# A decoder layer in one kernel: first gelus moved across a block's end, sums and copies in another order

## Chip, cores and metric

The kernel runs on one core of one Trainium2 chip. The metric is the device time of one execution in microseconds (us), the median of several runs.

## What is computed

The reference is one decoder layer with layer norms behind each part, in float32, for 4 batches of 512 positions with 128 features:

```python
x = layernorm(x + self_attention(layernorm(x)))       # 16 heads, relative positions
x = layernorm(x + cross_attention(x, ctx))            # ctx: 4 x 77 x 128, 16 heads of 8
# experts: 8 of them, the two likeliest per position count
gate = softmax(x @ Wg + bg); selected = gate * mask_of_top_2(gate)
selected /= selected.sum(-1) + 1e-8
h = gelu(x @ W1[e] + b1[e])                           # 128 -> 512
y = sum_e (h @ W2[e] + b2[e]) * selected[e]
x = layernorm(x + y)
```

Self attention is not touched by the change.

## The kernel before

There are three blocks of hand-ordered code: `self_attention`, `cross_attention` and `experts`. Within a block each engine has a fixed list of instructions and waits on semaphores; between two blocks all engines meet at a barrier. TensorE's results lie in `psum`, eight banks of 128x512.

*Cross attention, start.* Per batch b the stages are: the self attention's output product, its residual and statistics (`sums(b)` on DVE), the root on ScalarE (`root(b)`), the scaling (`hat(b)`, DVE), a transpose (`turn_x1`), its copy (`x1_T`, ScalarE), and four query products (`queries(b)`). Each query product n is split into a high part (`query_high(n)`, ScalarE, L865) and the stacked sum (`query_stack(n)`, DVE, L1025); `key_band(r)` (L871) spreads the keys. Then come 32 turns of scores, in a pipeline over eight units u per batch: `scores(b, u)` (TensorE, L1174), `shift(b, u)` (DVE: maximum L1035, subtraction L1040), `exp(b, u)` (ScalarE, L881), `turn_probs(b, u)` (TensorE transposes, L1222), `evac(b, u)` (ScalarE copies, L924), `weigh(b, u)` (L1236), `out_T` (L932), `turn_out` (L1246), `norm(b, k)` (DVE, L1077 and L1080). The first turns are woven into the last query products; `turn_probs(0, 0)` waits until all 16 query stacks are done, since it writes banks that they read.

*Cross attention, end.* Per batch: `turn_at2` (L1140), its copy `at2_T` (L959), the output product `cross_out` (L1145), `sums2` (residual L995, statistics L999 and L1004), `root2` (L964), `hat2` (L1009, L1012), `turn_x2` (L1140), two copies `x2_T` (x2T and its high part x2Th, L968 and L969), `low2` (the rest x2Tl, L1115), the gate's `logits` (L1291) and, for expert 0 and batch 0, `first_hidden(ch)` for the chunks 0 and 1 of 4 (L1303).

*Experts.* 32 turns, one per expert and batch; turn k of pair p has four chunks c. TensorE does `hidden(p, k, c)` (L1621: three matmuls of 512 columns into bank c) and `down(p, k-1, c)` (L1640: three matmuls into bank 4 + k mod 4), 24 matmuls a turn. ScalarE applies the gelu twice per chunk, to `hf` (L1470) and to its high part `hh` (L1474); DVE subtracts them (`low`, L1525, writing `hl`), and `add(p, k)` (L1548 and L1552) weights a finished sum with its share and adds it up. `hf` has one buffer per chunk, so the next turn's gelu waits for `low`. On DVE a slot is `low(p, k)` and then `add(p, k-2)`.

*The gate.* ScalarE's exp (L1459) waits for DVE's third gate step; DVE does 25 small linked steps, each waiting for the one before; behind steps 14, 18, 21 and 24 stands one chunk of `low` (`MEANWHILE`). Then `turn_sel` (TensorE, 32 matmul records, L1654) turns the shares, ScalarE copies them (`selS`, L1484), SyncE writes them to DRAM and reads them back spread over all partitions (`share`), and `add(0, 0)` waits for that.

*End.* `turn_sum(b)` (L1684) transposes the sums, DVE takes statistics (L1575) and scales, and the result is stored.

## Time and profile before

| | us |
|---|---|
| median of 3 runs | 730.73 |
| lowest, highest | 723.66, 731.84 |
| the profiled execution's own time | 725.53 |
| its span, first to last instruction | 723.8 |

A timeline row gives start, length, engine, line, operation with the written and the read tiles, how many instructions were merged (x), and in brackets the engine's idle time ahead of it with what ended it. One matmul of float32 operands is recorded as two. A row of windows gives, for a stretch, its length, the busy time of each engine with its instructions, and TensorE's granted clock (1.00 is full speed, 0.50 half). Before the gate's block starts, cross attention takes the span from about 405 to 528; the experts' block takes the rest.

### The profile page before, as it was taken

The page shows a single profiled execution, that of the slowest core. Times are in us where ns is not written, and L with a number is a line of the kernel's source. Part 1 is how long each engine was busy: PE and PEld are TensorE (multiplying, and loading weights), DVE is VectorE, ACT ScalarE, POOL GpSimd, SP SyncE. Part 2 cuts the span into 40 slices and gives each one's busy share as a digit, 9 for nine tenths or more (in the row PEclk, how much of TensorE's full clock was granted, in tenths as well). Part 3 has the DMA queues.
Part 4 walks back from the last instruction along what each step waited for, and adds up shares of the span by engine and source line. Part 5 has one row for each costly group of instructions (what it writes and reads, how often), then busy time and mean ns, then how long its engine had stood idle before and what let it go on. Part 6 is the DMA issues. An engine that isn't in the chain of part 4 may idle for free. (4 is left out here: it accounts for less than half of the span.)

```text
span 723.8 us, 16269 instructions
## 1 busy us (share of the span) xinstructions
PE 665.4 (92%) x5628; PEld 494.1 (68%) x5628; DVE 551.8 (76%) x1351; ACT 563.5 (78%) x875; POOL 345.8 (48%) x344
## 2 busy tenths in 40 slices
PE   4889999999999999999998788999689999999993
PEld 1356666676666766667677546888668888888882
DVE  5667777778777787777887498886765887787877
ACT  3668778788887888878865578998478999999993
POOL 4537766777667776777778413225000332133300
PEclk9989999999999999999999999999869999999997
DMA  3799999999999999999992200000004122122101
GB/s 127 297 376 356 392 389 401 400 386 403 393 394 383 380 393 384 381 393 372 394 376 106 60 1 1 1 0 1 1 1 149 65 83 87 30 87 87 58 0 59
DMA packets 34433, 156.48 MB, mean 216 GB/s; under 512 B 5995, under 2 KB 12447, under 8 KB 16959
## 3 DMA queue, kind: packets, MB, share of 16 engines
q1 hardware_dynamic: 33503, 154.56, 56.2%
q10 hardware_dynamic: 864, 1.05, 0.5%
q8 instruction: 40, 0.66, 0.4%
q14 instruction: 26, 0.21, 0.1%
HBM read 83.04 MB, written 72.56 MB: 215 GB/s over the span
## 5 line engine op out<-in xcount | busy, mean ns | idle before, releaser
L305 POOL TENSOR_SCALAR neg<-neg,nmax 128x512 f32<-128x512 f32 x128 | 214.2, 1674 | 98.0 <-DVE nmax L471 95.0
L471 DVE CUSTOM_DVE_ANT_0 neg<-psum,bd 128x512 f32<-128x512 f32 x256 | 175.4, 689 | 78.3 <-PE psum L624 76.3
L370 ACT ACTIVATE staged<-psum 128x1024 f32<-128x1024 f32 x121 | 124.3, 1027 | 54.6 <-PE psum L610 48.4
L377 ACT ACTIVATE probT<-psum 128x512 f32<-128x512 f32 x256 | 149.8, 597 | 17.2 <-PE psum L632 15.2
L632 PE MATMUL psum<-ident,neg 128*128 128x128 f32 x1024 | 155.3, 274 | 2.5 <-POOL neg L305 2.1
L632 PEld LDWEIGHTS psum<-ident,neg 128*128 128x128 f32 x1024 | 126.6, 141 | 30.6 <-issue 8.0
L624 PE MATMUL psum<-ksz,qus 128*128 128x512 f32 x256 | 135.5, 529 | 0.0
L1525 DVE TENSOR_TENSOR hl<-hf,hh 128x512 fp32r<-128x512 f32 x128 | 93.8, 738 | 37.9 <-ACT hh L1474 35.3
L1470 ACT ACTIVATE hf<-psum,b 128x512 f32<-128x512 f32 x128 | 88.2, 689 | 12.5 <-PE psum L1621 5.5
L1474 ACT ACTIVATE hh<-psum,b 128x512 fp32r<-128x512 f32 x128 | 87.3, 682 | 0.0
L610 PE MATMUL psum<-pos,qvs 32*128 32x512 f32 x256 | 64.6, 509 | 17.3 <-issue 10.6
L624 PEld LDWEIGHTS psum<-ksz,qus 128*128 128x128 f32 x256 | 48.6, 190 | 37.2 <-issue 33.9
L648 PE MATMUL psum<-probT,vz 128*32 128x128 f32 x2048 | 69.2, 276 | 0.7 <-ACT probT L377 0.7
L477 DVE TENSOR_SCALAR neg<-neg,nmax 128x512 f32<-128x512 f32 x128 | 65.5, 512 | 0.0
L1369 POOL COPY b2e<-b 128x1 f32 (+1 forms) x8 | 3.9, 482 | 117.5 <-DVE part L1548 70.2
L648 PEld LDWEIGHTS psum<-probT,vz 128*32 128x32 f32 x2048 | 52.0, 109 | 11.5 <-issue 10.4
L610 PEld LDWEIGHTS psum<-pos,qvs 32*128 32x128 f32 x256 | 24.6, 189 | 47.2 <-issue 35.2
L361 ACT ACTIVATE hi<-psum,biasm,lom 128x512 fp32r<-128x512 f32 x48 | 37.3, 777 | 19.8 <-DVE qvs L450 12.2
L1621 PE MATMUL psum<-x2Th,w1h 128*128 128x512 f32 x126 | 50.3, 399 | 2.0 <-ACT hh L1474 1.6
L1640 PE MATMUL psum<-hh,w2h 128*128 128x512 f32 x128 | 50.8, 397 | 0.0
L1640 PE MATMUL psum<-hl,w2h 128*128 128x512 f32 x128 | 50.1, 392 | 0.0
L1640 PE MATMUL psum<-hh,w2l 128*128 128x512 f32 x128 | 50.1, 391 | 0.0
(169 smaller groups left out, 1080.5 us busy)
## 6 DMA issues: line engine op xcount, KB each, us to landing
bd_rows<-staged SPq DMA_DIRECT2D x64, 1026.0 KB, 6.8
bd<-bd_rows SPq DMA_DIRECT2D x64, 1024.0 KB, 10.0
share<-gate_rows SPq DMA_DIRECT2D x8, 1024.0 KB, 4.7
bd_rows<-staged SPq DMA_DIRECT2D x64, 64.1 KB, 7.6
w<-in_w SPq DMA_DIRECT2D x16, 256.0 KB, 3.0
out<-final SPq DMA_DIRECT2D x4, 256.0 KB, 2.2
wst<-in_wst SPq DMA_DIRECT2D x1, 520.0 KB, 6.8
xr<-in_x SPq DMA_DIRECT2D x2, 256.0 KB, 5.4
```

The costliest lines, as they stand in the source:

```text
L305: pool.tensor_scalar(neg[:, n % NEGS, :], neg[:, n % NEGS, :], nmax[:, n % NEGS:n % NEGS + 1], None, ALU.subtract).then_inc(s_sub, 1)
L370: act.activation(staged[:, 2 * hp:2 * hp + 2, r, 1:ROW], psD, ACT.Copy).then_inc(s_row, 1)
L377: act.activation(probT[:, blk % 2, n % 4, :, :], psT[n % 2].rearrange("p (j i) -> p j i", j=QB), ACT.Exp, scale=-1.0).then_inc(s_exp, 1)
L471: v.tensor_tensor_reduce(neg[:, n % NEGS, :], psA[n % 2], bd[:, h % RING, n % QB, :], -SCALE, HUGE, ALU.add, ALU.min, nmax[:, n % NEGS:n % ...
L610: last = pe.matmul(bank[:, a, :], qvs[band, it % 2, r * P:(r + 1) * P], pos[band, it % HG, :], start=True, stop=True)
L624: pe.matmul(psA[n % 2], qus[:, it % 3, r * P:(r + 1) * P], ksz[:, it % 2, h, :], start=True, stop=True).then_inc(s_ac, 1)
L632: last = pe.transpose(psT[n % 2][:, j * P:(j + 1) * P], neg[:, n % NEGS, j * P:(j + 1) * P], ident[:])
L648: last = pe.matmul(psO[BAND * r:BAND * r + BAND, 0:P], vz[:, it % 2, j, h, :], probT[:, blk % 2, r, j, :], start=j == 0 and h % 2 == 0, st ...
L1470: act.activation(hf[:, c, :], psum[:, c, :], ACT.Gelu_apprx_tanh, bias=w.b1[:, par, c:c + 1]).then_inc(s["gelu"], 1)
L1474: act.activation(hh[:, k % 2, c, :], psum[:, c, :], ACT.Gelu_apprx_tanh, bias=w.b1[:, par, c:c + 1]).then_inc(s["gelu_high"], 1)
L1525: v.tensor_tensor(hl[:, k % 2, c, :], hf[:, c, :], hh[:, k % 2, c, :].bitcast(F32), ALU.subtract).then_inc(s["gelu_low"], 1)
L1640: last = pe.matmul(psum[:, bankY + k % YS, :], parts[0][a][:, par, c, :], parts[1][x][:, k % 2, c, :], start=c == 0 and (a, x) == PASSES[0 ...
```

## The change

- Cross attention's first turns: ScalarE gets a one-column exp behind `root(3)`, by which the Exp table is loaded there; `query_high(13)` stands ahead of `exp(0, 0)` and `query_stack(13)` ahead of `shift(0, 1)`. `turn_probs(0, 0)` waits for 14 stacks, and `weigh(0, 0)` for all 16.
- Its end: on ScalarE `at2_T(1)` and `(2)` stand ahead of `out_T`, `root2(1)` ahead of `at2_T(3)`; on DVE `sums2(1)` ahead of the last `norm`, `hat2(2)` ahead of `low2(0)`; on TensorE `logits(0)` ahead of `turn_x2(1)`.
- Expert 0's turn 0: all four `first_hidden` and all eight gelus (`first_gelu`) are in the cross attention's block, with the Gelu table loaded by a one-column gelu. `hf` and `hh` lie in the memory of `x1` and `q2s`.
- Experts: `turn_sel` stands in the third turn instead of the second; DVE does `low(0, 0)` whole behind gate step 3, and `MEANWHILE` holds chunks of turn 1. The gate's memset is done in the block before.
- End: `add(3, 5)` ahead of the last `low`; the four `down` parts ahead of all `turn_sum`.

ScalarE at cross attention's first turns, before (hi parts `q2h`, bands `k2z`, then the exps of `pr`):

```order
L865 ACTIVATE q2h<-psum,c_negc 128x512 x2
L855 ACTIVATE rstd<-mv,epsc 128x4
L865 ACTIVATE q2h<-psum,c_negc 128x512 x2
L871 ACTIVATE k2z<-k2h,c_negc 128x16x77
L859 ACTIVATE x2T<-psum 128x512
L865 ACTIVATE q2h<-psum,c_negc 128x512
L881 ACT_TABLE_LOAD
L881 ACTIVATE pr<-pr 128x616
L865 ACTIVATE q2h<-psum,c_negc 128x512 x2
L881 ACTIVATE pr<-pr 128x616
L865 ACTIVATE q2h<-psum,c_negc 128x512
```

and the same place now:

```order
L868 ACTIVATE q2h<-psum,c_negc 128x512 x2
L858 ACTIVATE rstd<-mv,epsc 128x4
L913 ACT_TABLE_LOAD
L913 ACTIVATE rstd<-epsc 128x1
L868 ACTIVATE q2h<-psum,c_negc 128x512 x2
L874 ACTIVATE k2z<-k2h,c_negc 128x16x77
L862 ACTIVATE x2T<-psum 128x512
L868 ACTIVATE q2h<-psum,c_negc 128x512 x2
L884 ACTIVATE pr<-pr 128x616
L868 ACTIVATE q2h<-psum,c_negc 128x512
L884 ACTIVATE pr<-pr 128x616
L868 ACTIVATE q2h<-psum,c_negc 128x512
```

The table load moved from behind query 12 to ahead of queries 10 and 11, the last key band and x1's last copy.

ScalarE at cross attention's end and the start of the experts' block, from the last root on, before (the branches are the block's end and the next one's start):

```order
L964 ACTIVATE rstd<-mv,epsc 128x4
L968 ACTIVATE x2T<-psum 128x512
L969 ACTIVATE x2Th<-psum 128x512
L968 ACTIVATE x2T<-psum 128x512
L969 ACTIVATE x2Th<-psum 128x512
L787 UNCONDITIONAL_BRANCH
L1456 UNCONDITIONAL_BRANCH
L1459 ACT_TABLE_LOAD
L1459 ACTIVATE gate_p<-gate_p 128x128
L1470 ACT_TABLE_LOAD
L1470 ACTIVATE hf<-psum,b 128x512
L1474 ACTIVATE hh<-psum,b 128x512
```

and now (the tiles `x` and `q2s` are `hf` and `hh` by their new memory's names):

```order
L968 ACTIVATE rstd<-mv,epsc 128x4
L1000 ACT_TABLE_LOAD
L1000 ACTIVATE gelu_table<-epsc 128x1
L972 ACTIVATE x2T<-psum 128x512
L973 ACTIVATE x2Th<-psum 128x512
L981 ACTIVATE x<-psum,b 128x512
L983 ACTIVATE q2s<-psum,b 128x512
L972 ACTIVATE x2T<-psum 128x512
L973 ACTIVATE x2Th<-psum 128x512
L981 ACTIVATE x<-psum,b 128x512
L983 ACTIVATE q2s<-psum,b 128x512
L981 ACTIVATE x<-psum,b 128x512
```

Four pairs of gelus moved ahead of the block's end; behind them the next block still loads Exp and then Gelu.

DVE at the start of the experts' block, before:

```order
L1538 TENSOR_TENSOR gate_p<-gate_p,gate_m 128x128
L1700 TENSOR_REDUCE gate_m<-gate_p 128x16
L1701 RECIPROCAL gate_m<-gate_m 128x16
L1702 TENSOR_TENSOR gate_p<-gate_p,gate_m 128x128
L1703 COPY gate_left<-gate_p 128x128
```

and now:

```order
L1561 TENSOR_TENSOR gate_p<-gate_p,gate_m 128x128
L1548 TENSOR_TENSOR hl<-x,q2s 128x512 x4
L1724 TENSOR_REDUCE gate_m<-gate_p 128x16
L1725 RECIPROCAL gate_m<-gate_m 128x16
L1726 TENSOR_TENSOR gate_p<-gate_p,gate_m 128x128
L1727 COPY gate_left<-gate_p 128x128
```

The four subtractions of turn 0 came between gate steps 3 and 4.

The diff, cut to its core:

```diff
@@ -71,8 +71,11 @@
...
             x2Tl = lsb("x2Tl", [P, B * S], F32R)
+            q2s = lsb("q2s", [P, B, HG, S], F32R)
             w = ExpertWeights(lsb, sem)
-            cross_attention(nc, t, ident, epsc, attn, xr, c, x2T, x2Th, x2Tl, w, psum)
+            x1 = lsb("x1", [P, NT, D])
+            w.hf, w.hh = x1[:].rearrange("p (c t) d -> p c (t d)", c=HID // P), q2s[:, 0:2, :, :]
+            cross_attention(nc, t, ident, epsc, attn, xr, c, x2T, x2Th, x2Tl, x1, q2s, w, psum)
             experts(nc, t, ident, epsc, x2T, x2Th, x2Tl, w, psum, out)
...
@@ -753,11 +756,10 @@
...
         rstd = sb("rstd2", [P, NT])
-        x1 = sb("x1", [P, NT, D])
+        mx_spare = sb("gelu_table", [P, 1])
         x1T = x2T[:].rearrange("p (b i) -> p b i", b=B)
...
         q2h = sb("q2h", [P, 2, S], F32R)
-        q2s = sb("q2s", [P, B, HG, S], F32R)
         q2w = sb("q2w", [P, 2, HG, P], F32R)
...
@@ -839,6 +841,7 @@
...
                 residual(B - 1)
+                pool.memset(w.selw[:], 0.0).then_inc(w.zeroed, 1)
                 for e in range(2):
...
@@ -907,12 +910,13 @@
...
                 root(3)
+                act.activation(rstd[:, 0:1], epsc[:], ACT.Exp).then_inc(s["warm"], 1)
                 queries_high(10, 11)
...
                 x1_T(3)
-                queries_high(12)
+                queries_high(12, 13)
                 exp(0, 0)
-                queries_high(13, 14)
+                queries_high(14)
                 exp(0, 1)
...
@@ -968,22 +972,37 @@
...
+                def first_gelu(ch):
+                    if ch == 0:
+                        act.wait_ge(w.loaded[0], 48)
+                        act.wait_ge(s["q_tile"], B * T)
+                        act.wait_ge(s["x1bo"], B)
+                    act.wait_ge(w.hidden_ps, ch + 1)
+                    act.activation(w.hf[:, ch, :], psum[:, ch, :], ACT.Gelu_apprx_tanh,
+                                   bias=w.b1[:, 0, ch:ch + 1]).then_inc(w.gelu, 1)
+                    act.activation(w.hh[:, 0, ch, :], psum[:, ch, :], ACT.Gelu_apprx_tanh,
+                                   bias=w.b1[:, 0, ch:ch + 1]).then_inc(w.gelu_high, 1)
+
                 finish(B - 1, CU)
                 at2_T(0)
-                finish(B - 1, CU + 1)
                 at2_T(1)
                 at2_T(2)
+                finish(B - 1, CU + 1)
                 finish(B - 1, CU + 2)
...
                 root2(0)
+                root2(1)
                 at2_T(3)
-                root2(1)
                 x2_T(0)
...
                 root2(3)
+                act.activation(mx_spare[:], epsc[:], ACT.Gelu_apprx_tanh).then_inc(s["warm"], 1)
                 x2_T(2)
+                first_gelu(0)
                 x2_T(3)
+                for ch in range(1, HID // P):
+                    first_gelu(ch)
...
@@ -1064,9 +1083,9 @@
...
                 shift(0, 0)
-                query_stacks(12)
+                query_stacks(12, 13)
                 shift(0, 1)
-                query_stacks(13, 14, 15)
+                query_stacks(14, 15)
...
@@ -1118,15 +1137,15 @@
...
                 sums2(0)
+                sums2(1)
                 for u in range(CU + 3, CU + CLEAD):
                     finish(B - 1, u)
-                sums2(1)
                 hat2(0)
...
                 sums2(3)
+                hat2(2)
                 low2(0)
-                hat2(2)
                 hat2(3)
...
@@ -1214,7 +1233,7 @@
...
                     if first(b) and u == 0:
-                        pe.wait_ge(s["q_stack"], B * HG)
+                        pe.wait_ge(s["q_stack"], B * HG - 2)
                     for a in range(2):
...
@@ -1228,6 +1247,8 @@
...
                         pe.wait_ge(s["v_tile"], 2 * (T * b + k + 1))
+                    if first(b) and u == 0:
+                        pe.wait_ge(s["q_stack"], B * HG)
                     if h == 0 and (k or not first(b)):
...
@@ -1319,8 +1340,8 @@
...
                 turn_x2(0)
+                logits(0)
                 turn_x2(1)
-                logits(0)
                 logits(1)
...
@@ -1328,6 +1349,8 @@
...
                 logits(3)
+                first_hidden(2)
+                first_hidden(3)
...
@@ -1343,8 +1366,10 @@
...
         self.order = sb("order", [P, E])
+        self.selw = sb("gate_sel", [P, NT, BAND])
         self.loaded = [sem("e_w_in0"), sem("e_w_in1")]
         self.consts_in, self.logits, self.hidden_ps = sem("e_consts_in"), sem("e_logits"), sem("e_hidden_ps")
+        self.gelu, self.gelu_high, self.zeroed = sem("e_gelu"), sem("e_gelu_high"), sem("e_gate_zeroed")
         self.high, self.split_done, self.shifts = sem("e_w_high"), sem("e_w_split"), sem("e_b2_column")
...
@@ -1400,8 +1425,7 @@
...
         share = sb("share", [P, 2, B * S])
-        hf = sb("hf", [P, C, S])
-        hh = sb("hh", [P, 2, C, S], F32R)
+        hf, hh = w.hf, w.hh
         hl = sb("hl", [P, 2, C, S], F32R)
...
@@ -1448,7 +1472,6 @@
...
             def _(pool):
-                pool.memset(selw[:], 0.0).then_inc(s["zeroed"], 1)
                 with pool.Fori(1, PAIRS) as p:
...
@@ -1468,21 +1491,21 @@
...
-                hidden(0, 0)
                 hidden(0, 1)
+                hidden(0, 2)
                 act.wait_ge(s["sel_ps"], 1)
                 act.activation(selS[:], psum[:, SEL_BANK, :], ACT.Copy).then_inc(s["selS"], 1)
-                for k in range(2, HEAD):
+                for k in range(3, HEAD):
                     hidden(0, k)
...
@@ -1510,7 +1533,7 @@
...
                     if step[0] in MEANWHILE:
-                        low_chunk(0, 0, MEANWHILE.index(step[0]))
+                        low_chunk(0, 1, MEANWHILE.index(step[0]))
                     v.wait_ge(s["gate_step"], step[0])
...
@@ -1531,11 +1554,12 @@
...
                 v.wait_ge(w.logits, 1)
-                v.wait_ge(s["zeroed"], 1)
+                v.wait_ge(w.zeroed, 1)
                 link(v.tensor_tensor(pr[:], psum[:, 4, 0:NT * E].rearrange("p (t e) -> p t e", e=E),
...
                 link(v.tensor_tensor(pr[:], pr[:], per_tile(m[:]), ALU.subtract))
+                low(0, 0)
                 choose(v, link, s["gate_exp"], pr, left, hit, sel, m, w.order, per_tile, all_tiles)
...
@@ -1558,15 +1582,17 @@
...
-                for k in range(1, HEAD):
+                for k in range(2, HEAD):
                     slot(0, k)
...
                         slot(p + 1, k)
-                for k in range(HEAD, STEPS):
+                for k in range(HEAD, STEPS - 1):
                     slot(PAIRS - 1, k)
+                add(PAIRS - 1, STEPS - 3)
+                low(PAIRS - 1, STEPS - 1)
                 add(PAIRS - 1, STEPS - 2)
...
@@ -1643,9 +1669,6 @@
...
-                for c in range(2, C):
-                    hidden(0, 0, c)
-
                 def turn_sel():
...
@@ -1663,12 +1686,13 @@
...
+                slot(0, 1)
                 for c in range(C):
-                    hidden(0, 1, c)
+                    hidden(0, 2, c)
                     if c == C - 1:
                         turn_sel()
-                    down(0, 0, c)
-                for k in range(2, HEAD):
+                    down(0, 1, c)
+                for k in range(3, HEAD):
                     slot(0, k)
...
@@ -1679,15 +1703,15 @@
...
                     pe.wait_ge(s["acc"], E * B - B + b + 1)
-                    pe.wait_ge(s["gelu_high"], C * (E * B - 1) + b + 1)
+                    pe.wait_ge(w.gelu_high, C * (E * B - 1) + b + 1)
                     for q in range(QB):
...
                     down(PAIRS - 1, STEPS - 1, c)
-                    turn_sum(c) if c < B - 1 else None
-                turn_sum(B - 1)
+                for b in range(B):
+                    turn_sum(b)
...
```

## Rows read from the trace of the kernel before

**Rows 1.** Windows, one stretch of the experts' turns: columns in the first line.

```profile
core 0: us, PE busy (x) PEld busy (x) DVE busy (x) ACT busy (x) POOL busy (x), PEclk, DMA share, GB/s
544.00:706.00 162.00, 162.00 (x716) 134.13 (x715) 125.98 (x176) 150.34 (x238) 35.18 (x30) 1.00 0.21 72
```

**Rows 2.** Timeline, cross attention's first turns: start, length, engine, line, operation, tiles.

```profile
431.41 1.33 ACT L871 ACTIVATE k2z<-k2h,c_negc 128x1232 fp32r<-128x1232 f32 x1
...
434.74 0.69 ACT L865 ACTIVATE q2h<-psum,c_negc 128x512 fp32r<-128x512 f32 x1 [1.50 <-PE psum L1159]
...
435.44 1.28 ACT L881 ACT_TABLE_LOAD   x1
...
436.74 0.72 ACT L881 ACTIVATE pr<-pr 128x616 f32<-128x616 f32 x1
...
439.82 0.69 DVE L1025 SCALAR_TENSOR_TENSOR q2s<-psum,q2h 128x512 fp32r<-128x512 f32 x1 [0.47 <-ACT q2h L865]
...
440.66 1.07 PE L1222 MATMUL psum<-ident,pr 128*77 128x128 f32 x8 [3.11 <-DVE q2s L1025]
...
441.26 0.80 DVE L1040 TENSOR_TENSOR pr<-psum,mx 128x616 f32<-128x616 f32 x1
...
442.91 1.07 ACT L924 ACTIVATE pT<-psum 77x512 f32<-77x512 f32 x2
...
444.03 1.04 PE L1222 MATMUL psum<-ident,pr 128*77 128x128 f32 x8
```

**Rows 3.** Timeline, cross attention's end, up to the barrier.

```profile
506.98 1.08 ACT L959 ACTIVATE attT<-psum 128x512 f32<-128x512 f32 x2
...
509.93 0.26 DVE L1077 RECIPROCAL rin<-psum 128x16 f32<-128x16 f32 x1 [1.82 <-PE psum L1246]
...
516.90 0.66 PE L1140 MATMUL psum<-ident,y 128*128 128x128 f32 x4 [2.48 <-DVE y L1012]
...
520.64 1.11 PE L1140 MATMUL psum<-ident,y 128*128 128x128 f32 x4
...
526.56 1.71 PE L1291 MATMUL psum<-wg,x2T 128*128 128x8 f32 x8
...
528.55 1.28 ACT L1459 ACT_TABLE_LOAD   x1 [1.95 <-PEq L787]
```

**Rows 4.** Windows, the clock ahead of its fall and after its return.

```profile
515.00:517.00 2.00, 0.10 (x1) 0.10 (x2) 1.93 (x12) 0.84 (x3) 0.00 (x0) 1.00 0.00 0
...
538.00:540.00 2.00, 2.00 (x10) 1.66 (x9) 1.91 (x6) 1.65 (x4) 0.00 (x0) 0.98 0.00 0
```

**Rows 5.** Timeline, the gate and the experts' first turns.

```profile
530.60 0.29 DVE L1700 TENSOR_REDUCE gate_m<-gate_p 128x16 f32<-128x128 f32 x1 [0.45 <-ACT gate_p L1459]
...
531.82 0.69 ACT L1470 ACTIVATE hf<-psum,b 128x512 f32<-128x512 f32 x1
...
533.13 0.80 PE L1621 MATMUL psum<-x2Th,w1h 128*128 128x512 f32 x1 [1.64 <-ACT hh L1474]
...
538.95 0.28 DVE L1717 TENSOR_TENSOR gate_sel<-gate_sel,gate_m 128x128 f32<-128x128 f32 x1
...
540.60 2.46 PE L1654 MATMUL psum<-ident,gate_sel 128*32 128x128 f32 x32
...
551.10 0.75 DVE L1548 SCALAR_TENSOR_TENSOR part<-psum,b2e,share 128x512 f32<-128x512 f32 x1 [0.34 <-DMA share<-gate_rows]
...
552.49 1.29 DVE L1525 TENSOR_TENSOR hl<-hf,hh 128x512 fp32r<-128x512 f32 x2
```

**Rows 6.** Timeline, the last sums.

```profile
707.01 0.39 PE L1640 MATMUL psum<-hh,w2h 128*128 128x512 f32 x1
...
709.96 0.66 PE L1684 MATMUL psum<-ident,x2T 128*128 128x128 f32 x4 [0.97 <-DVE x2T L1552]
...
711.21 1.68 DVE L1575 BATCH_NORM_STATS2 st<-psum 128x6 f32<-128x128 f32 x8
...
712.80 0.73 DVE L1548 SCALAR_TENSOR_TENSOR part<-psum,b2e,share 128x512 f32<-128x512 f32 x1
```

More of the change, by code:

```diff
@@ L1410, in experts @@
         shiftc = sb("shift3", [P, NT])
[L1412 removed]
+        names = ["gate_step", "gate_exp", "sel_ps", "selS", "gate_rows", "gelu_low", "out_ps", "weighted",
                  "acc", "accT_ps", "st", "mv", "sq", "rstd", "shift", "final", "final_act", "stored"]
```

15 lines of the change are left out of this document (7 added, 8 removed).

## The prediction

> **What bounds the kernel now.** I read the windows first, then the timeline of four stretches: cross attention's first turns, its end, the gate with the experts' first turns, and the last sums. Over 162 us of the experts' turns TensorE is busy all of the time at full clock, 716 matmuls of 0.226 us [rows 1]. A turn (24 matmuls) is 5.43 us, and nothing in the change makes one shorter. So the kernel has a long bound stretch, and what is changed lies where TensorE waits, ahead of it and behind it. A delay of the first expert's turns reaches the end whole. I call TensorE's start of down(0, 3, 0), the first part of the fourth turn's sum, the hand-over: from there on both kernels should run alike until the last turn.
>
> **Part A, cross attention's first turns.** Now ScalarE's Exp table is loaded behind the fourth query product has come (435.44, 1.28 us), between query_high(12) and exp(0, 0) [rows 2]. The change puts the load and a one-column exp behind root(3), ahead of query_high(10, 11), key_band(3) and x1_T(3). ScalarE has no gap there; all that follows is 1.4 later (1.28 and about 0.1 for the column): key_band(3) at 432.8 instead of 431.41. For it and for x1_T(3) TensorE waits with scores(0, 0) and queries(3), so query_high(12) comes at 436.1 instead of 434.74, and ScalarE's 1.50 of idle time ahead of it [rows 2] stays as long. What the load leaves free behind it brings exp(0, 0) to 437.6 only, since query_high(13) stands ahead of it now; DVE does query_stack(13) before shift(0, 1), so exp(0, 1) waits until 440.0 for its subtraction, query_high(15) follows, and query_stack(15) starts at about 441.3, where it was 439.82. The exact wait lets the first transposes start at about 439.0 instead of 440.66, but ScalarE's evacuation of them stands behind query_high(15), so it comes when it came. DVE's shift(0, 2) is 1.5 late (its subtraction at 442.8, was 441.26); exp(0, 2) then starts at 443.6, the evacuation behind it at 444.25 instead of 442.91, its first half is done at 444.8, and the transposes that stood at 444.03 start at 444.85. TensorE, DVE and ScalarE are then all 0.8 to 0.9 late, and the turns that follow have no gap that gives it back. I take +0.85. Bounds: 0, if the earlier first transposes carry through (0.9 and more of ScalarE's wait would have to be absorbed), and +1.5, if DVE's full delay sets the pace.
>
> On the table switch a page bears. In the trace the exp starts 1.30 after its load [rows 2], so a switch costs the load and nothing more. The Trainium skill (ScalarE: Activation LUTs, What ACT_TABLE_LOAD costs) adds a drain of about 1.38 to each switch, 2.66 in all. By that, an estimate, the early Exp load would cost 1.4 more and the new Gelu load another 0.5, and the sum would be 735.2; I go by the row.
>
> **Part B, cross attention's end.** All times from here on are without A's 0.85. DVE sat idle for 1.82 ahead of norm(3) (509.93) [rows 3]; sums2(1) fills that, since at2_T(1) and (2) no longer wait behind out_T (506.98 before; now about 504.7 to 505.8), and cross_out(1) and (2) end about 1 earlier. norm(3) itself stays at 510.0, and with it the chain over turn_at2(3) and cross_out(3); hat2(0) is 1.9 earlier, but turn_x2(0) waits behind cross_out(3) and gains 0.7. logits(0) now stands ahead of turn_x2(1): two copies (1.1) and 1.7 of logits (1.71 for one batch in rows 3) bring that to 516.5, 0.4 ahead of 516.90. turn_x2(2) comes at 519.5 instead of 520.64. From there to the end of logits(3) the order is that of before, 1.1 earlier: 527.15 instead of 528.27 (526.56 and 1.71). The Gelu load lies at 518.5 to 520.0, ahead of x2_T(2) at 520.65: 0.6 of cover.
> Behind logits(3) the change puts first_hidden(2) and (3): work moved out of the next block, two groups of three matmuls, 1.3 each at half clock, to 529.8. Then ScalarE's last two gelus, each 0.69 (531.82 in rows 5), 1.3 together, and 0.3 of barrier (528.55 less 528.27). The block ends at 531.5 instead of 528.55: +2.95, in which DVE and the gate stand still. Bounds: 2 to 3.8.
>
> **Part C, the gate and the first turns.** T is the new block's start. Before, the chain from gate step 4 to step 25 was 530.60 to 539.23, 8.6 with four low chunks in it [rows 5]. It began 2.05 behind the block's start. Now low(0, 0), four subtractions of 0.69, stands behind step 3: step 4 at T+3.8, step 25 done at T+12.4. ScalarE loads Exp and Gelu again in that time (T+0 to T+3.1), and its gelus of turn 1 begin at T+3.1: covered.
> TensorE: hidden(0, 1, 0) at T, down(0, 0, 0) at T+1.8 when the first low chunk is there, then seven groups. They take 0.68 each at full clock and 1.3 at half. The granted clock was 1.00 while TensorE was nearly idle at 515 to 517, had fallen to half by 520.64 (four transposes 1.11 instead of 0.66 [rows 3]), and was 0.98 only at 538 to 540 [rows 4], behind 4.9 us of work without a gap (from 533.13). With a return some way into the turn the seven groups run partly at half: the turn ends at T+8.2 to T+9.8, I take T+9.0 (all at full clock would be T+6.6). The gate's transposes (32 matmuls, 2.46) now stand one turn later, behind hidden(0, 2, 3): seven groups more, T+13.8, past step 25. Before, they stood at 540.60, T+12.05.
> From their start to DVE's first add, over selS, the rows' way through DRAM and the shares' broadcast, it is 10.5 (540.60 to 551.10, where DVE waited for the DMA) [rows 5]. This is not shortened. Now the add starts at T+24.3; behind it on DVE are 1.39 of the add itself and low(0, 3, 0), 0.7, for which down(0, 3, 0) waits: T+26.4. TensorE would be there at T+13.8+2.46+0.68+5.43+0.68, T+23.0, so it stands still for 3.4 us. Before, low(0, 3, 0) was done at 553.15 and TensorE came at about 555.35, without a wait.
> The hand-over is at 531.5+26.4 = 557.9, was 555.35: B and C together +2.55. Bounds: +0.4 (both early ends) to +4.2 (both late).
>
> **Part D, the last sums.** add(3, 5) now precedes low(3, 7), and TensorE does all four down parts before the four sum transposes. The last turn begins at 707.01 [rows 6]; four groups of 0.68 end at 709.73, the first transposes (0.66) let DVE's eight stats start at 710.4 instead of 711.21, so the last add starts at 712.0 instead of 712.80 (the wait of 0.97 at 709.96 goes). -0.8; bounds -1.2 and 0. What follows is DVE's own chain, unchanged.
>
> **Edits taken at nothing.** The new places of x1 and q2s move no time; the waits on q_tile and x1bo ahead of the first gelu are for POOL work long done. The gate's memset moves to POOL before the weight splits, where it delays them by 0.5, far ahead of first_hidden(0). If it did not, the gate would start 0.5 later and only the transposes' slack (1.4) would shrink.
>
> **The sum.** +0.85 +2.55 -0.8 = +2.6 us. The profiled execution took 725.53 (span 723.8 and 1.7 around it), so 728.1 for such a one; the median of the runs is 5.2 above it, so 733.3. About 1%, 7.3 us, is what a measurement of this kernel can tell from no change, so this is no change.
>
> **Rivals.**
> The clock does not fall at cross attention's end, because logits(0) and turn_x2(1) now lie where TensorE was idle. For: 2.3 us more of TensorE's work in that gap. Against: the same mix of logits, transposes and first parts ran at half clock up to the block's end, without a return. Price: the block ends 2.7 earlier, the transposes stand at step 25, T+12.5, and the hand-over is 528.8+25.2 = 554.0, -1.35; with A and D -1.3: 729.4.
> The share wait does not appear (the way of the rows turns out shorter, or DVE has slack): TensorE's 3.4 go, and the sum is -0.8: 729.9. Against: DVE waited 0.34 for this DMA already [rows 5].
> Slower: TensorE's new wait of 3.4 lets the clock fall again, as it fell after the 2.48 of idle time ahead of 516.90 [rows 3]. For: the wait is longer. Against: it did not fall over the 3.11 of idle time ahead of 440.66 [rows 2]. Price: turns at half clock until it returns; 3.4 at half cost 1.7, 10 at half cost 5: 735.0 to 738.3. Over 1% is reached from 9.4 us at half clock.
> The table load early does what it should and A is -0.5 instead of +0.85: 732.0, inside the forecast.
>
> **Chances.** Forecast 0.60; clock kept 0.10; no share wait 0.10; clock fallen again 0.20, a fifth of it beyond 1%. The runs of before reach from 7.1 below their median to 1.1 above. The range reaches from 3.4 below the best rival, for a low draw of the median, to near the end of the slow one: 726 to 737.5. Faster by over 1% needs a low draw on top of a rival, 0.02; slower by over 1% is 0.04 and 0.02 for a draw, 0.06; within 1% 0.92. With nearly all of it on one side, the forecast's own range is 731 to 736.
>
> **What would show it.** TensorE's first transposes of probabilities earlier, but the third 0.85 later; the block's end 3.8 later (A with it); a DVE wait for share of about 8 us instead of 0.34, and 3.4 of idle time on TensorE ahead of down(0, 3, 0); turns of 5.43 after it; the last add 0.8 closer to the last turn's begin. The prediction is wrong if the gate's transposes come before T+12 or the hand-over less than 1 us or more than 5 us later than 555.35.

## The result: 0.8% slower, inside the range, by way of a term that was sized wrong

The changed kernel takes 736.17 us (median of 20 runs, 728.81 to 737.88), the kernel before in the same rounds 729.59 (723.66 to 731.84). The ratio is 1.0083, 95% interval 1.0061 to 1.0105. The forecast was 733.3 in a range of 726 to 737.5, and "within 1%". The runs of the changed kernel fall into two heaps: four at 728.8 to 730.5, sixteen at 732.8 to 737.9.

The profiled execution took 734.9 (span 733.0, mean granted clock 0.957), where that of before took 725.53 (723.8, 0.973). By landmarks that both traces have, the changed kernel is late by:

| landmark | before | after | late by | this part |
|---|---|---|---|---|
| x2T copy ahead of the first turns (code of both is the same) | 426.45 | 427.62 | 1.17 | +1.17 |
| cross_out(0) starts | 505.00 | 510.60 | 5.60 | A: +4.43 |
| first load of the experts' block | 528.55 | 537.50 | 8.95 | B: +3.35 |
| down(0, 3, 0), the hand-over | 555.37 | 562.73 | 7.36 | C: -1.59 |
| the last turn starts | 707.01 | 717.13 | 10.12 | behind the share wait: +2.76 |
| the last add | 712.80 | 722.09 | 9.29 | D: -0.83 |

The first 1.17 us arose where the code of both kernels is the same; they are no effect of the new order. Where a time is called "net" below, it is counted from the x2T copy, so that they are out of it.

### The profile page after: what moved, and what is told of

The parts are those of the page before. It is cut to its first block and busy times, and to the rows that moved or that the text cites. A ratio compares the mean times of both kernels' runs of the same rounds, so it can differ in the third digit from the quotient of the medians.

```text
span 733.0 us, 16273 instructions
## 1 busy us (share of the span) xinstructions
PE 674.6 (92%) x5628; PEld 501.5 (68%) x5628; DVE 551.4 (75%) x1351; ACT 566.8 (77%) x878; POOL 346.2 (47%) x344
## 5 line engine op out<-in xcount | busy, mean ns | idle before, releaser
L1548 DVE TENSOR_TENSOR hl<-x,q2s 128x512 fp32r<-128x512 f32 x128 | 93.0, 737 | 31.5 <-ACT q2s L1497 29.1
L1493 ACT ACTIVATE x<-psum,b 128x512 f32<-128x512 f32 x124 | 85.6, 691 | 18.3 <-PE psum L1647 8.2
L1497 ACT ACTIVATE q2s<-psum,b 128x512 fp32r<-128x512 f32 x124 | 84.6, 682 | 0.0
L1666 PE MATMUL psum<-q2s,w2h 128*128 128x512 f32 x128 | 51.1, 399 | 3.6 <-DVE hl L1548 3.6
L1666 PE MATMUL psum<-q2s,w2l 128*128 128x512 f32 x128 | 50.5, 395 | 0.0
```

The costliest lines, as they stand in the source:

```text
L1493: act.activation(hf[:, c, :], psum[:, c, :], ACT.Gelu_apprx_tanh, bias=w.b1[:, par, c:c + 1]).then_inc(w.gelu, 1)
L1548: v.tensor_tensor(hl[:, k % 2, c, :], hf[:, c, :], hh[:, k % 2, c, :].bitcast(F32), ALU.subtract).then_inc(s["gelu_low"], 1)
L1666: last = pe.matmul(psum[:, bankY + k % YS, :], parts[0][a][:, par, c, :], parts[1][x][:, k % 2, c, :], start=c == 0 and (a, x) == PASSES[0 ...
```

## The profile after

**Part A, the first turns.** The windows of the changed kernel (granted clock is the column PEclk) have two stretches at half clock in the place where before has none:

```profile
core 0: us, PE busy (x) PEld busy (x) DVE busy (x) ACT busy (x) POOL busy (x), PEclk, DMA share, GB/s
...
433.00:435.00 2.00, 0.66 (x4) 0.42 (x4) 1.35 (x3) 2.00 (x4) 1.27 (x1) 1.00 0.00 0
435.00:436.00 1.00, 0.91 (x4) 0.85 (x5) 0.07 (x1) 0.52 (x2) 0.00 (x0) 0.60 0.00 0
436.00:438.00 2.00, 2.00 (x5) 0.97 (x5) 1.53 (x2) 0.00 (x0) 1.41 (x4) 0.50 0.00 0
...
439.00:445.00 6.00, 4.48 (x24) 2.92 (x23) 4.74 (x7) 4.13 (x7) 0.61 (x1) 1.00 0.00 0
...
446.00:452.00 6.00, 5.75 (x38) 4.53 (x35) 3.71 (x5) 4.39 (x8) 1.59 (x3) 0.50 0.00 0
```

And in its timeline:

```profile
431.16 1.28 ACT L913 ACT_TABLE_LOAD   x1
...
433.70 1.33 ACT L874 ACTIVATE k2z<-k2h,c_negc 128x1232 fp32r<-128x1232 f32 x1
...
435.09 1.36 PE L1193 MATMUL psum<-k2z,q2w 128*128 128x308 f32 x4 [1.32 <-ACT k2z L874]
...
436.25 4.78 PE L1178 MATMUL psum<-x2T,c_wq 128*128 128x512 f32 x8
...
438.20 0.69 ACT L868 ACTIVATE q2h<-psum,c_negc 128x512 fp32r<-128x512 f32 x1 [2.68 <-PE psum L1178]
...
441.15 1.03 PE L1241 MATMUL psum<-ident,pr 128*77 128x128 f32 x8
...
444.25 1.07 PE L1241 MATMUL psum<-ident,pr 128*77 128x128 f32 x8 [1.34 <-ACT pT L928]
...
447.27 1.96 PE L1241 MATMUL psum<-ident,pr 128*77 128x128 f32 x8 [0.25 <-ACT pT L928]
```

The load at 431.16 stands ahead of the last key band (433.70), and TensorE waits 1.32 for that (435.09), where it waited 0.19 in the kernel before. The clock falls right behind. The eight query matmuls then take 4.78 instead of 3.59, and ScalarE's idle time ahead of its next eviction, 1.50 in [rows 2], is 2.68 (438.20). The first transposes of probabilities start at 441.15 instead of 440.66, which is 0.68 earlier net. The second ones (444.25; before 442.07) wait 1.34 for ScalarE's copies of the first ones, and the clock falls again: it is 0.50 from 446 to 452. Net, the second transposes are 1.01 late, the third (447.27; before 444.03) 2.07, and at cross_out(0) it is 4.43. So over three quarters of the loss at A arises behind the second wait.

**Part B, the end of cross attention.** The timeline answers to [rows 3]:

```profile
516.19 0.66 PE L1159 MATMUL psum<-ident,attn 128*128 128x128 f32 x4 [1.75 <-DVE attn L1099]
...
517.53 2.07 PE L1164 MATMUL psum<-c_wo,attT 128*128 128x128 f32 x8 [0.69 <-ACT attT L963]
...
521.63 1.06 PE L1312 MATMUL psum<-wg,x2T 128*128 128x8 f32 x8 [1.17 <-ACT x2Th L973]
...
524.51 1.28 ACT L1000 ACT_TABLE_LOAD   x1
...
525.55 1.09 PE L1159 MATMUL psum<-ident,y 128*128 128x128 f32 x4
...
535.96 0.69 ACT L981 ACTIVATE x<-psum,b 128x512 f32<-128x512 f32 x1
...
537.50 1.28 ACT L1482 ACT_TABLE_LOAD   x1 [0.27 <-PEq L789]
```

TensorE waits 1.75 for the attention's last tiles, and at 517.53 it works at half clock: eight matmuls of the last output product in 2.07, where the eight of cross_out(3) in the kernel before took 1.16. The clock comes back for the first logits (521.63, 1.06) and is half again from 524 to 541 (four transposes in 1.09 at 525.55), where before it was half from 518 on. ScalarE's last pair of gelus begins at 535.96 and ends at 537.2, and the next block's first load stands at 537.50.

**Part C, gate and first turns,** with T = 537.50; rows that answer to [rows 5]:

```profile
538.62 2.50 DVE L1548 TENSOR_TENSOR hl<-x,q2s 128x512 fp32r<-128x512 f32 x4
...
549.37 0.28 DVE L1741 TENSOR_TENSOR gate_sel<-gate_sel,gate_m 128x128 f32<-128x128 f32 x1
...
549.97 2.46 PE L1677 MATMUL psum<-ident,gate_sel 128*32 128x128 f32 x32
...
560.60 0.75 DVE L1572 SCALAR_TENSOR_TENSOR part<-psum,b2e,share 128x512 f32<-128x512 f32 x1 [8.41 <-issue]
...
561.99 2.49 DVE L1548 TENSOR_TENSOR hl<-x,q2s 128x512 fp32r<-128x512 f32 x4
...
562.73 0.80 PE L1666 MATMUL psum<-q2s,w2h 128*128 128x512 f32 x1 [3.27 <-DVE hl L1548]
```

Step 25 ends at T+12.2, the gate's transposes start at T+12.5, DVE waits 8.41 (it waited 0.34) and adds at T+23.1. The four low chunks follow, TensorE waits 3.27, and down(0, 3, 0) starts at T+25.2. The windows around it:

```profile
560.00:562.00 2.00, 0.00 (x0) 0.00 (x0) 1.37 (x3) 0.00 (x0) 0.00 (x0) 0.88 0.99 397
562.00:564.00 2.00, 1.27 (x3) 1.08 (x4) 2.00 (x5) 1.27 (x2) 0.00 (x0) 0.50 0.94 268
564.00:568.00 4.00, 4.00 (x10) 3.05 (x10) 3.13 (x5) 1.27 (x2) 0.00 (x0) 0.50 0.08 18
```

**Part D,** answering to [rows 6]:

```profile
717.13 0.39 PE L1666 MATMUL psum<-q2s,w2h 128*128 128x512 f32 x1
...
722.09 0.73 DVE L1572 SCALAR_TENSOR_TENSOR part<-psum,b2e,share 128x512 f32<-128x512 f32 x1
```

From the last turn's begin to the last add it is 4.96; it was 5.79.

## The experiments

Two theories. The clock theory: the order of the change costs about what the prediction's terms say, and the rest of the time is lost because TensorE runs at half clock behind new short waits, at the first turns (A) and behind the share wait (C). Its rival, the order theory: the reordered evictions and the waits cost this by themselves, and the clock's falls are hidden or would happen anyway. All ratios are to the kernel before in the same rounds, five rounds each.

**1. The change without part A.** `query_high`, `query_stack`, the early Exp and the split wait as before.

```diff
-                act.activation(rstd[:, 0:1], epsc[:], ACT.Exp).then_inc(s["warm"], 1)
...
-                queries_high(12, 13)
+                queries_high(12)
                 exp(0, 0)
-                queries_high(14)
+                queries_high(13, 14)
```

> The changed kernel with cross attention's first turns as before (Exp loaded at its first use, query 13 and its stack behind exp and shift, one wait for all 16 stacks). The changed kernel stood at 1.0083 of before, some 6 us. Order theory (the prediction's part A): the early load shifts the last key band and with it the turns, 0.85 us, so this is at 1.007. Clock theory: the shift opens two gaps on TensorE behind which its clock falls, 4.4 us in all in the profiled run, so this is at 1.002, and its granted clock is 1.00 from 433 to 450.

Measured: 728.09 us, ratio 1.0007 [0.9983, 1.0032]. Undoing part A brings back 0.76 of the 0.83%. The clock theory's 1.002 lies inside the interval, the order theory's 1.007 does not. Not all of it lies in the first turns. Cross attention's end, from cross_out(0) to the experts' first load, has the code of the changed kernel here, and yet takes 25.06 us, where it took 26.90 there: the last output product runs at full clock.

```profile
512.50 1.16 PE L1163 MATMUL psum<-c_wo,attT 128*128 128x128 f32 x8 [0.69 <-ACT attT L962]
```

The expectation of full clock from 433 to 450 was missed. In this profile, too, there is a fall of the clock, behind the same wait that the kernel before has at 440.66 [rows 2] without one (timeline, then windows):

```profile
439.83 1.90 PE L1240 MATMUL psum<-ident,pr 128*77 128x128 f32 x8 [3.10 <-DVE q2s L1043]
```

```profile
440.00:442.00 2.00, 2.00 (x10) 2.00 (x10) 1.19 (x2) 0.83 (x2) 0.00 (x0) 0.50 0.00 0
```

So the wait does not always bring a fall: the code of this stretch is that of before, the wait is as long, and one execution shows the fall and the other not. The fall is the usual case. The profiles of runs 8, 9, 10 and 12, which have before's first turns as well, all show it behind the same wait of 3.1 us; here runs 8 and 12:

```profile
442.69 1.74 PE L1240 MATMUL psum<-ident,pr 128*77 128x128 f32 x8 [3.11 <-DVE q2s L1043]
```

```profile
440.64 1.63 PE L1226 MATMUL psum<-ident,pr 128*77 128x128 f32 x8 [3.11 <-DVE q2s L1025]
```

The eight transposes take 1.6 to 2.0 there instead of 1.07. Of six profiles with this code, only the one that the prediction read kept the clock. What this does to the +4.43 is worked out behind run 12. The wait of 2.8 us for the share and half clock behind it are in this profile as well (window 555 to 560: clock 0.66).

**2. The kernel before with part A alone.** The same pieces, put into the kernel before.

> The kernel before with the new first turns alone. Order theory: +0.85 us, 1.001. Clock theory: +4.4 us where the clock falls twice, +2 where it falls once: 1.003 to 1.006, with half-clock stretches between 435 and 452. The end of cross attention and the experts are as before.

Measured: 731.51 us, 1.0045 [1.0025, 1.0065], 3.3 us by the ratio: part A is a cost by itself, four times the 0.85. The clock is 0.66, 0.67 and 0.65 in the windows 435 to 440, 445 to 450 and 450 to 455.

**3. The order of part A without its load, and 4. its load without the order.**

```diff
@@ 3: order alone (ScalarE; VectorE's query_stack and TensorE's wait alike)
-                queries_high(12)
+                queries_high(12, 13)
                 exp(0, 0)
-                queries_high(13, 14)
+                queries_high(14)
@@ 4: load alone
                 root(3)
+                act.activation(rstd[:, 0:1], epsc[:], ACT.Exp).then_inc(s["warm"], 1)
                 queries_high(10, 11)
```

> The kernel before with the first turns in the changed order and with the split wait for the query stacks, but without the early Exp load. Clock theory (the first turns cost time because TensorE's clock is at half speed for several us after short gaps, and the early load is what makes the first of these gaps, ahead of the first scores): the gap ahead of the first scores is 0.2 us as before, at most one stretch at half speed follows, and the time is within 0.3% of the kernel before (ratio 0.998 to 1.003). Order theory (the reordered evictions themselves cost the 0.45% that the first turns cost with the load): 1.004 or more with TensorE at full clock from 430 to 460.

> The kernel before with nothing but the early Exp load. Clock theory: the load of 1.28 us stands ahead of the last key band, TensorE waits 1.2 to 1.4 us longer ahead of the first scores, and a stretch at half speed follows in the query matmuls (437 to 440); ratio 1.001 to 1.004. Order theory: the load only changes places, the profile shows full clock up to 460, ratio 0.999 to 1.001.

Measured: order alone 0.9982 [0.9964, 1.0000], load alone 0.9978 [0.9957, 0.9999]. Neither half costs anything that can be measured; the forecast of a cost for the load alone (1.001 to 1.004) missed, although its wait was there as foreseen (1.33 ahead of the first scores) and a stretch at half clock too (435 to 440 at 0.66). With the load alone the clock was full from 440 to 460, with the order alone it fell once (440 to 445, 0.66). The kernel before usually has one fall here as well (run 1), so one fall is no loss against it. Only both together show two falls, in each of the four profiles with the whole of part A and nothing filled there (the changed kernel and runs 2, 6 and 7).

**5. Part A alone, with its two waits filled.** On TensorE, ahead of the wait for the key bands and of the second turn of probabilities, eight transposes of the identity into a bank that is free there (nobody reads them):

```diff
+                def filler(bank):
+                    for _ in range(8):
+                        pe.transpose(psum[:, bank, 0:P], ident[:], ident[:])
...
                 turn_x1(3)
+                pe.wait_ge(s["v2"], B)
+                filler(1)
                 pe.wait_ge(s["k_band"], 4)
...
                 def turn_probs(b, u):
+                    if first(b) and u == 1:
+                        pe.wait_ge(s["q_stack"], B * HG - 1)
+                        filler(6)
```

> The kernel before with the whole change of the first turns, and on TensorE 8 transposes of the identity more ahead of the first scores' wait for the key bands and 8 more ahead of the second turn of probabilities (their results are overwritten): they lie in the two gaps of 1.3 us. Clock theory: granted clock 1.00 from 430 to 460, the query matmuls at 3.6 us for eight again, and a ratio of 1.000 to 1.0015 where the same kernel without them has 1.0045. Order theory: the ratio stays at 1.0035 to 1.0055.

Measured: 726.87 us, 0.9993 [0.9971, 1.0016], where the same kernel without the filling has 1.0045. The order of the real work is the same in both. TensorE's timeline:

```profile
430.55 1.04 PE L1153 MATMUL psum<-ident 128*128 128x128 f32 x8
...
432.05 1.03 PE L1179 MATMUL psum<-k2z,q2w 128*128 128x308 f32 x4 [0.46 <-ACT k2z L871]
...
432.91 3.59 PE L1164 MATMUL psum<-x2T,c_wq 128*128 128x512 f32 x8
...
438.43 1.09 PE L1153 MATMUL psum<-ident 128*128 128x128 f32 x8
...
439.73 1.07 PE L1232 MATMUL psum<-ident,pr 128*77 128x128 f32 x8 [0.21 <-ACT pT L925]
```

The waits of 1.32 and 1.34 are 0.46 and 0.21, the eight query matmuls take 3.59, and the clock is 1.00 in every window from 430 to 455. This decides for the clock theory in part A. It also shows what the order costs when the clock is kept:

```profile
442.75 1.07 PE L1232 MATMUL psum<-ident,pr 128*77 128x128 f32 x8 [0.77 <-ACT pT L925]
```

These are the third transposes. The x2T copy stands at 424.57 in this profile, so they are 0.60 later net than at 444.03 before, and cross_out(0), at 503.84, is 0.72 later.

**6. The changed kernel with the share wait filled.**

```diff
                 for k in range(3, HEAD):
                     slot(0, k)
+                pe.wait_ge(s["selS"], 1)
+                for _ in range(16):
+                    pe.transpose(psum[:, SEL_BANK, 0:P], ident[:], ident[:])
                 with pe.Fori(0, PAIRS - 1) as p:
```

> The changed kernel with 16 transposes of the identity more on TensorE, into a bank that nobody reads any more, ahead of down(0, 3, 0), so in its wait of 3.3 us for the share. Clock theory: the wait's end does not move, but the 7 us at half speed that follow it are gone, so the kernel is 2 to 2.7 us shorter than the changed kernel: ratio to the kernel before 1.0045 to 1.0055 where the changed kernel has 1.0083. Rival (the wait alone costs, and the clock falls there because of what went before): no gain, 1.0075 to 1.009.

Measured: 731.01 us, 1.0044 [1.0025, 1.0064], against 1.0083: 0.39%, 2.8 us, where the landmarks had 2.76 behind the wait. (The two intervals just touch; by the profiles, the stretch from the experts' first load to the end is 2.6 shorter.) DVE's add comes no earlier, 23.1 behind the block's first load as in the changed kernel, and TensorE's wait goes on to the same event, but the matmuls behind it are at full clock:

```profile
556.87 1.91 PE L1699 MATMUL psum<-ident 128*128 128x128 f32 x16
...
558.58 0.75 DVE L1572 SCALAR_TENSOR_TENSOR part<-psum,b2e,share 128x512 f32<-128x512 f32 x1 [8.27 <-DMA share<-gate_rows]
...
560.71 0.51 PE L1666 MATMUL psum<-q2s,w2h 128*128 128x512 f32 x1 [1.23 <-DVE hl L1548]
```

```profile
562.00:564.00 2.00, 2.00 (x10) 1.67 (x9) 1.97 (x4) 1.42 (x3) 0.00 (x0) 1.00 0.15 34
564.00:566.00 2.00, 2.00 (x10) 1.67 (x9) 1.74 (x3) 1.98 (x4) 0.00 (x0) 1.00 0.01 4
```

**7. The changed kernel with the low parts ahead of the adds.** VectorE does low(0, 2), low(0, 3), add(0, 0), add(0, 1), so that no low part waits behind an add that waits for the share.

```diff
-                for k in range(2, HEAD):
-                    slot(0, k)
+                low(0, 2)
+                low(0, 3)
+                add(0, 0)
+                add(0, 1)
```

> The changed kernel with one order changed on DVE: low(0, 3) ahead of add(0, 0), which waits for the gate's shares. Share theory: TensorE's wait of 3.3 us ahead of down(0, 3, 0) goes, and with it the half-clock stretch behind it (2.7): 6 us less than the changed kernel, 1.000 of before. Rival (the wait moves on): add(0, 0) still ends late, so down(0, 4, 0) or low(0, 4) waits instead and less than 2 us is gained: 1.006.

Measured: 729.39 us, 0.9997 [0.9968, 1.0027], 0.86% under the changed kernel. TensorE has no wait there at all:

```profile
545.00:560.00 15.00, 15.00 (x88) 12.39 (x87) 8.27 (x18) 12.06 (x21) 0.00 (x0) 1.00 0.27 95
...
560.00:565.00 5.00, 5.00 (x23) 4.13 (x22) 4.68 (x8) 4.64 (x9) 0.00 (x0) 1.00 0.74 258
```

**8. The same without part A** (edits 1 and 7 together).

> Both edits on the changed kernel: old first turns, and low(0, 3) ahead of add(0, 0). If clock and share theory hold and add up: 4.4 + 6 less than the changed kernel, 4 us less than before, 0.994. By the order theory and with the wait moving on: 1.004. By share theory and order theory: 0.999.

Measured: 725.06 us, 0.9960 [0.9936, 0.9983]: faster than before. It lies between the 0.994 of repairs that add up and the 0.999 of the share theory alone. The two repairs bring 0.76 and 0.86% apart and 1.23% together; with intervals of 0.2 to 0.3% each, this can't be told from adding up.

**9. The kernel before with the order of the sums, roots and copies and the last sums,** but with the gelus left in the experts' block.

```diff
-                finish(B - 1, CU + 1)
                 at2_T(1)
                 at2_T(2)
+                finish(B - 1, CU + 1)
...
                 turn_x2(0)
+                logits(0)
                 turn_x2(1)
-                logits(0)
```

> The kernel before with the new order of sums, roots and copies at cross attention's end and the new last sums, but the first expert's gelus left where they were, and no change of the first turns. By the prediction's terms: the order brings the block's end some 1.1 us closer and the last sums 0.8, so 1.9 us shorter, ratio 0.9975 (0.996 to 0.999). Rival: the order gains nothing, since the clock at half speed sets that stretch, 0.9989 and above. Against the changed kernel without its first turns (1.0007) the difference is what moving the gelus costs.

Measured: 725.50 us, 0.9954 [0.9932, 0.9975]: a gain of 3.4 us, where the prediction's terms had 1.9 and the expectation at most 2.9 (0.996). Where it is gained stays open: in this profile the stretch from cross_out(0) to the experts' first load takes 23.91, no less than with the old order (23.55 before, 23.97 in runs 3, 4 and 5), and the rest is 0.4 shorter than before. Against run 1 (1.0007) moving the gelus costs 0.5%; against run 8 (0.9960), where the share wait is gone, it costs nothing that can be measured. So what the moved gelus cost is by all signs the share wait and the clock behind it, not the later block end: with the wait gone, the experts' block is 4.4 and 5.2 us shorter than before in the profiles of runs 7 and 8 (table below), which more than pays for the later end. Edit 7 on the kernel of run 9 was not measured.

**10 and 11. Versions to beat both kernels.** Run 8's kernel with the waits at cross attention's end filled too; and the whole changed kernel with edit 7 and the waits filled at the first turns and at the end.

```diff
                 finish(B - 1, CU + 4)
+                filler(3, 12)
                 turn_at2(3)
+                filler(5, 6)
                 cross_out(3)
                 turn_x2(0)
+                filler(5, 9)
                 logits(0)
                 turn_x2(1)
+                filler(6, 6)
                 logits(1)
                 turn_x2(2)
+                filler(7, 6)
                 first_hidden(0)
```

> The changed kernel with its first turns undone and the two low parts and sums ahead of the loop (the version that had 0.9960), and on TensorE 12, 6, 9, 6 and 6 transposes of the identity more in the waits at cross attention's end (ahead of the last turn of the attention, the last output product, the first and second logits, and the first hidden layer). Clock theory: granted clock 1.00 from 520 to 540 where it was 0.50, the four first hidden layers at 1.3 us for three matmuls shorter, block end 2 to 4 us earlier; ratio 0.991 to 0.9935. Rival: ScalarE's and VectorE's copies and gelus set that stretch whatever TensorE's clock, ratio 0.995 to 0.997.

> The whole changed kernel, its first turns too, with the two low parts and sums ahead of the loop and TensorE's gaps filled both at the first turns (8 and 8 transposes) and at cross attention's end (12, 6, 9, 6, 6). Clock theory: every part of the change then costs what its order alone costs, so within 0.2% of the version without the first turns: 0.991 to 0.995. Rival (the first turns cost time by their order): 0.995 or more.

Measured: 723.38 us, 0.9929 [0.9905, 0.9953], and 721.77 us, 0.9905 [0.9877, 0.9933] (8 and 6 runs): the best of this study. Windows of the second, and its block start:

```profile
520.00:525.00 5.00, 4.90 (x37) 4.22 (x37) 3.51 (x11) 4.82 (x9) 0.00 (x0) 1.00 0.00 0
525.00:530.00 5.00, 2.89 (x14) 1.83 (x13) 1.37 (x4) 4.43 (x7) 0.00 (x0) 1.00 0.00 0
```

```profile
529.02 0.48 PE L1663 MATMUL psum<-x2Th,w1h 128*128 128x512 f32 x1 [2.07 <-PEq L789]
```

The clock is full up to the block's end, the three matmuls of a first hidden layer take 0.94 (525.32 to 526.26 in its timeline) instead of 1.63 in run 8's (529.01 to 530.64), and the block starts at 529.02 with all four pairs of gelus done. In the first, one fall was left (0.66 from 520 to 525). With the clock kept, part A costs nothing: the version with it is not slower than the one without.

**12. The kernel before with its own waits at cross attention's end filled,** 48 transposes in six places.

> The kernel before, unchanged in its order, with transposes of the identity on TensorE in the waits at cross attention's end: 7 ahead of the second output product, 6 ahead of the last turn of the attention, 6 ahead of the last output product, 5 and 18 ahead of the first two turns of x2, 6 ahead of the first hidden layer. It tells what of 0.9905 (the changed kernel with low parts ahead and gaps filled) is the filling and what the change. If the filling is worth what the clock alone gives (full clock from 513 to 530), ratio 0.994 to 0.9975, and the rest, 0.3 to 0.6%, is the change. Rival: the filling is worth all of it, 0.9905 to 0.993, and the change nothing.

Measured: 729.44 us, 1.0007 [0.9991, 1.0024]. Both expectations missed. The fillings covered most of their waits, but one was left open:

```profile
515.63 2.13 PE L1152 MATMUL psum<-ident 128*128 128x128 f32 x18
...
522.00 0.66 PE L1140 MATMUL psum<-ident,y 128*128 128x128 f32 x4 [1.33 <-DVE y L1012]
```

```profile
520.00:525.00 5.00, 3.67 (x22) 3.29 (x22) 4.40 (x16) 1.43 (x4) 0.00 (x0) 0.79 0.00 0
525.00:530.00 5.00, 5.00 (x22) 4.67 (x21) 0.69 (x1) 1.09 (x2) 0.00 (x0) 0.50 0.00 0
```

Ahead of turn_x2(2) TensorE waits 1.33, and the clock falls there as before; what the fillings gained up to then is not seen at the end. A version of before with every wait covered was not made, so this run does not tell what the clock alone is worth in the old order. In the new order it can be read: run 11 is run 7 with the seven fillings, 0.9905 against 0.9997, 0.92% or 6.7 us; run 10 is run 8 with five of them, 0.9929 against 0.9960, whose intervals overlap. How the 0.95% of run 11 divides between order and clock stays open.

**The stretches in all profiles.** Each row is one execution. A is from the x2T copy to cross_out(0), B from there to the experts' first load, and the rest goes on to the last instruction.

| | first turns | A | B | rest |
|---|---|---|---|---|
| before | old | 78.55 | 23.55 | 195.3 |
| changed kernel | new | 82.98 | 26.90 | 195.5 |
| 1 | old | 79.95 | 25.06 | 194.6 |
| 2 | new | 82.92 | 23.56 | 195.3 |
| 3 | order alone | 78.70 | 23.97 | 195.7 |
| 4 | load alone | 79.91 | 23.97 | 195.6 |
| 5 | new, filled | 79.27 | 23.97 | 194.6 |
| 6 | new | 83.42 | 26.55 | 192.9 |
| 7 | new | 82.91 | 26.94 | 190.9 |
| 8 | old | 79.94 | 25.06 | 190.0 |
| 9 | old | 80.94 | 23.91 | 194.9 |
| 10 | old | 79.95 | 23.23 | 190.8 |
| 11 | new, filled | 79.27 | 21.65 | 190.2 |
| 12 | old | 79.94 | 24.01 | 195.2 |

With the old first turns, A usually takes 79.94 or 79.95 (run 9: 80.94); the 78.55 of the prediction's profile is the exception. Against the usual one, the new first turns are 3.0 slower (82.92 to 79.94), and not 4.4. That agrees with the 3.3 us of run 2. The other variants come near their ratios in the same way: order alone -1.2 (0.9982), new and filled -0.7 (0.9993), load alone 0.0 (0.9978, whose interval ends at 0.9999).

## Why the prediction was right or wrong

**Part A: the step that failed.** "TensorE, DVE and ScalarE are then all 0.8 to 0.9 late" was worked out by ScalarE's queue at full clock. The early load does delay the key band as the step has it (by 1.1 on TensorE), but the step asked of each new wait only whom it delays, and not what TensorE's clock does behind it. Two waits of 1.3 us (the second was not foreseen at all) were followed by two falls: +4.43 in the profiled executions, +3.3 by the ratio of run 2, and none that can be measured with the waits filled (run 5). The base was wrong too: the forecast took the clock that one profile of before showed at 440.66 for the usual one, and five others show a fall there, which costs 1.4 (2.4 in run 9). The +0.85 itself was a good size for the order at full clock: +0.72 in run 5's profile, the first transposes 2.15 earlier net where 1.66 were forecast, the third 0.60 later for 0.82. As a ratio it would be 1.0012, which lies inside run 5's interval, as 1 does. In the changed kernel the first transposes were only 0.68 earlier net.

**Part B: the work as forecast, the size in part by luck.** +3.35 for a forecast of 2.95, bounds 2 to 3.8: the two hidden layers at half clock, the last gelus, the block's change are all in the trace. But the forecast let the clock fall with the logits, and it fell at the last output product, came back for logits(0) and fell again. In runs 1 and 8, with the same code and the clock kept up to turn_x2(2), B is +1.51, below the lower bound. So some 1.8 of the 3.35 is an earlier fall, which the three profiles with the new first turns and this code at the end show (26.55 to 26.94) and the two with the old ones don't. Run 9, with the old first turns and the new order alone, has such a fall too; what decides it is not shown. The 1.1 that the order was to gain is not seen by itself in run 9's profile (23.91), although that run gained more than the terms gave (with D, 3.4 for 1.9).

**Part C: right in mechanism, a little long.** Step 25 at T+12.2 for T+12.4; the gate's transposes at T+12.5 and not T+13.8, because the granted clock was full from T+3.4, so that the turns ahead of them ended sooner; the add at T+23.1 for T+24.3; DVE's wait 8.41 for about 8; the low parts behind it 3.27 of wait on TensorE for 3.4; the hand-over at T+25.2 for T+26.4. B and C together +1.76 for +2.55.

**Part D: right,** -0.83 for -0.8.

**The rivals.** The slower one came true beside the forecast: the clock fell behind the wait of 3.27, 2.76 us by the landmarks and 2.8 by run 6, where 1.7 to 5 were given. It had a chance of 0.20, argued down because the clock had held over 3.11 at 440.66; five other profiles show the same wait with a fall, so that one profile was no evidence of a rule. The clock was not kept at cross attention's end (it came back for two windows only, 520 to 524 at 0.86 and 0.99), and the share wait did appear.

**The sum.** The forecast's +2.6 is the sum of what the order does. The measured 6.0 (0.83%) holds two falls of the clock at A and one behind the share wait. The time, 736.17, lay beyond the forecast's own range (731 to 736) and inside the whole one because that reached to the slow rival; terms that came out lower (C) set off part of A. The forecast also stood on a median of 730.7 for the kernel before, and 20 runs gave 729.59, which brought it 1.1 nearer. By its own signs the account failed, though the number held: the block's end was to come 3.8 later and came 8.95 later, and the prediction called itself wrong if the hand-over was more than 5 later than 555.35; it was 7.4 later (6.2 net).

**The table switches.** The first activation behind the Exp and the Gelu load starts 1.30 and 1.29 behind the load's start in the changed kernel (the Exp load at 431.16, its one-column exp at 432.46; the Gelu load at 524.51, its column at 525.80). The Trainium skill (ScalarE: Activation LUTs, What ACT_TABLE_LOAD costs) adds a drain to each; the measurement decides, and shows the load alone. That 736.17 lies near the estimate of 735.2 that this rule gave is chance.

## What to carry to other kernels

A wait on TensorE that looks like 1 to 3 us can cost as much again behind it: price each new wait twice, once at full clock and once with the next stretch at half clock, and count which of TensorE's neighbours has slack there. If a wait of this kind cannot be removed by order, put work into it; transposes that nobody reads made 2.8 us of difference at one wait and 6.7 at seven. Read more than one profile of the kernel before: the one used here had kept a clock that the others lost. And an add that waits for a transfer should not stand ahead of small work for which TensorE waits.

## What the runs showed of the hardware

The granted clock fell behind waits of 1.3 us on TensorE (435.09 and 444.25 of the changed kernel). These did not stand in work without gaps: from 433 to 435 TensorE was busy for 0.66 of 2 us, and the transposes at 433.11 had waited 1.16. Behind a wait of 3.1 us in the same code it fell in five profiled executions and held in one.

That accounts for a part of why the executions of one kernel spread over 7 to 9 us: the four fastest of the changed kernel have a mean granted clock of 0.960 to 0.967, the sixteen others 0.946 to 0.959. It is not all of it. The x2T copy, ahead of everything that the change touches in the order of work, stands anywhere from 424.47 to 428.96 in the profiles.

The Trainium skill (TensorE: Matmul & The Clock Gate, A second HAM failure mode: psum-queue depth-cycling) describes a kernel that cycles through PSUM banks, in which the engine is often idle for a moment between groups of matmuls and swings between the two levels; the trace of the changed kernel agrees as far as its two falls go, with 1.32 and 1.34 of idle time and 0.50 behind each.

Half clock is not twice the time for the kernel. From the second to the fifth transposes of probabilities, with the clock at 0.50 for most of it, the changed kernel took 9.40 us (444.25 to 453.65), and the kernel before 5.99 (442.07 to 448.06). At 436 to 438 half clock delayed ScalarE, whose idle time grew by 1.18.
